# A GNN chain: neighbour product in the last norm's pass, gathered rows split for two fp32r products

**Profiler page.** How to read it: one execution, slowest core, us unless ns; L and a number is a source line. 1 busy time by engine, 2 the same in 40 slices (tenths; PEclk the granted TensorE clock), 3 DMA queues, 4 the chain that set the end, 5 groups by cost and what they waited for, 6 DMA issues and landing times.

```text
span 4044.5 us, 50240 instructions
## 1 busy us (share of the span) xinstructions
PE 3721.0 (92%) x16481; PEld 2769.3 (68%) x16481; DVE 2709.5 (67%) x5366; ACT 2001.1 (49%) x3200; POOL 1508.8 (37%) x1787
## 2 busy tenths in 40 slices
PE   6899977999999989898899889999999996789999
PEld 5677765777777765686488568877767771157777
DVE  7656545999999978645844887755556665532776
ACT  4666664565565547545744667742222222223332
POOL 3443103566566546102500532222225556642222
PEclk9999988999999999999999989999999995579999
DMA  3233212222222227223222346643335554443222
GB/s 112 78 101 110 98 72 93 89 85 92 85 89 91 83 82 257 97 99 101 67 94 98 99 135 217 217 140 99 97 114 163 159 158 138 135 151 129 97 98 94
DMA packets 262774, 466.52 MB, mean 115 GB/s; under 512 B 64491, under 2 KB 64747, under 8 KB 262515
## 3 DMA queue, kind: packets, MB, share of 16 engines
q1 hardware_dynamic: 201074, 349.85, 25.6%
q0 software_dynamic: 61440, 113.43, 10.3%
HBM read 298.20 MB, written 248.79 MB: 135 GB/s over the span
## 4 chain that ended last, share of the span: by engine, by line
PE 76%; DVE 7%; issue 5%; ACT 4%; DMA 4%; POOL 2%; POOLq 0%; DVEq 0%; ACTq 0%; SPq 0%
PE acc L617 17%; PE acc L619 17%; PE acc L618 17%; PE yps L1372 9%; PE tps L624 7%; DMA rr<-table,slot_src 3%; PE acc L1314 2%; DVE st_all L1471 1%; DVE kept L1380 1%; POOL rr L609 1%; PE yps L624 1%; PE acc L624 1%; ACT rows L755 1%; PE acc L794 1%; PE acc L796 1%
## 5 line engine op out<-in xcount | busy, mean ns | idle before, releaser
L617 PE MATMUL acc<-w_hi,kz_lo 128*128 128x512 f32 x2056 | 840.8, 409 | 29.9 <-DVE kz_lo L1390 28.0
L619 PE MATMUL acc<-w_hi,kz_hi 128*128 128x512 f32 x2056 | 809.8, 394 | 0.0
L618 PE MATMUL acc<-w_lo,kz_hi 128*128 128x512 f32 x2056 | 805.4, 392 | 0.0
L1372 PE MATMUL yps<-rr,sel 128*128 128x512 f32 x1106 | 668.3, 691 | 131.5 <-DMA rr<-table,slot_src 110.4
L609 POOL DMA_INDIRECT rr<-table,slot_src x395 | 408.4, 1034 | 860.8 <-issue 591.9
L1395 ACT ACTIVATE kz_hi<-tps 128x512 fp32r<-128x512 f32 x356 | 213.0, 599 | 847.2 <-PE tps L624 847.1
L1380 DVE SCALAR_TENSOR_TENSOR kept<-yps,dinv,kept 128x512 f32<-128x512 f32 x474 | 355.3, 750 | 393.7 <-PE yps L1372 393.5
L617 PEld LDWEIGHTS acc<-w_hi,kz_lo 128*128 128x128 f32 x2056 | 389.5, 189 | 100.9 <-issue 27.4
L619 PEld LDWEIGHTS acc<-w_hi,kz_hi 128*128 128x128 f32 x2056 | 388.8, 189 | 87.7
L618 PEld LDWEIGHTS acc<-w_lo,kz_hi 128*128 128x128 f32 x2056 | 390.6, 190 | 72.9 <-issue 0.2
L1372 PEld LDWEIGHTS yps<-rr,sel 128*128 128x128 f32 x1106 | 202.2, 208 | 303.2 <-DMA rr<-table,slot_src 240.0
(11 more groups left out here) (242 smaller groups left out, 8156.8 us busy)
## 6 DMA issues: line engine op xcount, KB each, us to landing
table<-tb SPq DMA_DIRECT2D x356, 256.0 KB, 3.2
table<-kept SPq DMA_DIRECT2D x158, 256.0 KB, 2.0
x_d<-y_buf SPq DMA_DIRECT2D x79, 256.0 KB, 3.4
table<-tb_buf SPq DMA_DIRECT2D x79, 256.0 KB, 3.5
kept<-table SPq DMA_DIRECT2D x79, 256.0 KB, 4.3
rr<-x_d SPq DMA_DIRECT2D x79, 256.0 KB, 2.9
x_d<-kept SPq DMA_DIRECT2D x79, 256.0 KB, 3.2
x_in<-x_d SPq DMA_DIRECT2D x79, 256.0 KB, 2.9
```

Source lines behind the costliest of these rows:

```text
L617: pe.matmul(y, lo[:, cs], wh[:, w_at + c, :], start=open_ and c == 0, stop=False)
L618: pe.matmul(y, hi[:, cs], wl[:, w_at + c, :], start=False, stop=False)
L619: last = pe.matmul(y, hi[:, cs], wh[:, w_at + c, :], start=False, stop=close and c == KC - 1)
L1372: pe.matmul(yps[t % 2][:, :], sel[:, t % 2, :], rr5[:, t % 5, :] if agg else rr[:, t % 3, :], start=True, stop=True)\
```

**Old kernel.**

- median of 3 runs: 4042.26 us (4041.48 to 4042.71)
- profiled execution: own time, span: 4046.18 us, 4044.5 us
- busy: PE, DVE, ACT, POOL: 92%, 67%, 49%, 37%
- GCN 2, stretch 2677 to 3002 us: PE, DVE busy: 323.41, 175.55 us
- GCN 3, stretch 3009 to 3334 us: PE, DVE, POOL busy: 322.81, 207.64, 179.20 us
- last norm, stretch 3342 to 3568 us: PE, DVE busy, PE clock: 159.63, 132.99 us, 0.52
- SAGE edges, stretch 3578 to 3710 us: PE busy: 130.72 us
- SAGE nodes, stretch 3714 to 4044 us: PE, DVE busy: 324.11, 224.65 us
- mean of one, last norm: mix, statistics, sel: 751, 683, 276 ns

**Reference program.**

```python
def gcn(x, W, b):                       # layer 2 is three of these, relu between them
    h = x @ W
    return seg(h[row] * norm[:, None], col) + b      # self loops among the edges
# layer 3 (SAGE)
neigh = seg(feature[src], dst)
hk_neigh = neigh / maximum(degs, 1.0)[:, None]
hk = concatenate([feature, hk_neigh], -1) @ W + b
return relu(hk)
```

**Patch.** In GCN 2, GCN 3, the last norm and SAGE nodes, each gathered tile is split into fp32r parts `rr_hi` (ScalarE) and `rr_lo` (VectorE, over `rr` in place), and the sum is two fp32r products. The last norm's pass also turns its tile and applies the neighbour half of W to it, and writes that to the table; the edge pass is gone. In SAGE nodes the own product, scaled by the degree, and the sum share one accumulator. `rr_hi` and `x2_in` lie where `raw` lies, and `x2_in` has two buffers.

```diff
-        x2_in = sb("x2_in", [P, 4, D], F32, raw_area)
+        rr_hi = sb("rr_hi", [P, 2, D], F32R, raw_area)
+        x2_in = sb("x2_in", [P, 2, D], F32, raw_area)
...
+        def rows_hi(act, p_, t):
+            act.wait_ge(*at_dma(p_ + "kg", t, 3))
+            if t >= 2:
+                act.wait_ge(*at(p_ + "ks", t - 1))
+            nc.scalar.activation(rr_hi[:, t % 2, :], rr[:, t % 3, :], ACT.Copy).then_inc(S(p_ + "rhi"), 1)
+        def rows_lo(dve, p_, t):
+            dve.wait_ge(*at(p_ + "rhi", t + 1))
+            dve.tensor_tensor(rr_lo[:, t % 3, :], rr[:, t % 3, :], rr_hi[:, t % 2, :].bitcast(F32), ALU.subtract)\
+                .then_inc(S(p_ + "rlo"), 1)
         def summed(pe, p_, t, evicted):
...
+                pe.wait_ge(*at(p_ + "rlo", t + 1))
+                pe.matmul(y, sel_r[:, t % 2, :], rr_lo[:, t % 3, :], start=True, stop=False)
+                pe.matmul(y, sel_r[:, t % 2, :], rr_hi[:, t % 2, :], start=False, stop=True).then_inc(S(p_ + "ks"), 1)
...
         def gcn_sync(sp, p_):
...
-                if p_ == "G3" and t + 4 < NT:
+                if p_ == "G3" and t + 2 < NT:
                     sp.wait_ge(*at("G3kow", t + 1))
-                    sp.dma_start(x2_in[:, t % 4, :], rows_of(x2_d, t + 4)).then_inc(S(f"G3xl2{t % 4}"), 16)
+                    sp.dma_start(x2_in[:, t % 2, :], rows_of(x2_d, t + 2)).then_inc(S(f"G3xl2{t % 2}"), 16)
         def gcn_pool(pool, p_, is_crowded):
...
             for t in range(-3, NT):
                 if t + 3 < NT:
                     wide_gather(pool, p_, t + 3, end, col)
                 if p_ == "G3" and t >= 0:
...
-                    pool.wait_ge(*at_dma("G3xl2", t, 4))
+                    pool.wait_ge(*at_dma("G3xl2", t, 2))
                     pool.tensor_tensor(r, r, b_row[:, :], ALU.add).then_inc(S("G3xb"), 1)
         def gcn_scalar(act, p_):
...
                 if t >= 1:
                     table_out(act, p_, t - 1)
+                if 4 <= t + 4 < NT:
+                    rows_hi(act, p_, t + 4)
         def gcn_vector(dve, p_, is_crowded):
...
+            for t in range(-1, NT + 1):
+                if t + 1 < NT:
                     split_z_lo(dve, p_, t + 1, tps[(t + 1) % 2][:, :], clip=True)
+                if 2 <= t + 3 < NT + 1 and t + 2 < NT and t >= 0:
+                    mix(dve, p_, t + 2)
+                if 4 <= t + 4 < NT:
+                    select(dve, p_, t + 4)
+                    rows_lo(dve, p_, t + 4)
                 if t >= 1:
                     if p_ == "G3":
                         dve.wait_ge(*at("G3xb", t))
-                        own_out(dve, p_, t - 1, x2_in[:, (t - 1) % 4, :])
+                        own_out(dve, p_, t - 1, x2_in[:, (t - 1) % 2, :])
...
         def last_norm_vector(dve, is_crowded):
...
+            for t in range(-4, NT):
+                if 1 <= t + 5 < NT:
+                    rows_lo(dve, "G4", t + 5)
+                if 0 <= t + 1 < NT:
+                    split_z_lo(dve, "G4", t + 1, tps[(t + 1) % 2][:, :])
+                n, i = t + 4, t % 2
+                if n < NT:
+                    mix(dve, "G4", n)
+                if 2 <= n + 2 < NT:
+                    select(dve, "G4", n + 2)
...
         def last_norm_tensor(pe, is_crowded):
...
             for t in range(NT):
-                summed(pe, "G4", t, "kmix")
+                if t + 1 < NT:
+                    last_norm_turn(pe, t + 1)
+                dense(pe, "G4", t, ("ktb",))
+                if t + 4 < NT:
+                    summed(pe, "G4", t + 4, "kmix")
```

More of the change, by code:

```diff
@@ L64, in build @@
                    "back": "w3mm", "h": "lnh", "gh": "lnh", "zh_hi": "zhi", "kzhi": "zhi", "zu_hi": "hi1",
-                   "kap": "hi1", "zp_hi": "hi2", "kscale": "hi2", "nm": "m1", "kev": "m2", "ntb": "mout",
+                   "kap": "hi1", "zp_hi": "hi2", "kscale": "hi2", "rhi": "hi2", "rlo": "lo2", "scaled": "nx", "nm": "m1", "kev": "m2", "ntb": "mout",
                    "ktb": "mout", "zh_lo": "zlo", "kzlo": "zlo", "zu_lo": "lo1", "kow": "lo1", "zp_lo": "lo2",
@@ L121, in build @@
         slot_src_b = sb("slot_src_b", [P, NTT], I32)
-        slot_edge = sb("slot_edge", [P, NTT], I32)
         slot_node = sb("slot_node", [P, NTT])
@@ L126, in build @@
         rdeg = sb("rdeg", [P, NTT])
+        degm = sb("degm", [P, NTT])
         minus_half = sb("minus_half", [P, 8])
@@ L159, in build @@
         dst_col = sb("dst_col", [P, ET], I32, first)
+        slot_edge = sb("slot_edge", [P, NTT], I32, first)
         lane = sb("lane", [P, 1], I32, first)
@@ L236, in build @@
         raw_area = ExitStack()
[L237 to L240, removed]
-        x2_in = sb("x2_in", [P, 4, D], F32, raw_area)
+        rr_hi = sb("rr_hi", [P, 2, D], F32R, raw_area)
+        half_area = ExitStack()
+        hf_buf = sb("hf_buf", [P, 2, D], F32, half_area)
+        half_area.close()
+        x2_in = sb("x2_in", [P, 2, D], F32, raw_area)
         raw_area.close()
@@ L251, in build @@
         rows_area.close()
+        rows_area = ExitStack()
+        rr_lo = sb("rr_lo", [P, 3, D], F32R, rows_area)
+        rows_area.close()
         rr = sb("rr", [P, 3, D])
+        rows_area = ExitStack()
+        o_buf = sb("o_buf", [P, 2, D], F32, rows_area)
+        rows_area.close()
         tb = sb("tb", [P, 2, D])
+        rows_area = ExitStack()
+        sel_r = sb("sel_r", [P, 2, P], F32R, rows_area)
+        rows_area.close()
         sel = sb("sel", [P, 2, P])
@@ L293, in build @@
             plan(w_, "wlo", KC)
-        for w_ in ("G1", "G2", "G3", "SE", "F"):
+        for w_ in ("G1", "G2", "G3", "G4", "F"):
             plan(w_, "wl", 16)
@@ L338, in build @@
                 plan(p_, name, NT)
-        plan_ring("G3", "xl2", NT, 4)
+        plan_ring("G3", "xl2", NT, 2)
         plan("G3", "xb", NT)
         plan_ring("G4", "kput", NT, 2)
-        for name, total in (("ln_k", NT), ("ln_ko", 2 * NT), ("pow_k", 2 * NT), ("gh", NT)):
+        for name, total in (("ln_k", NT), ("ln_ko", 2 * NT), ("pow_k", 2 * NT), ("gh", NT), ("kt", NT), ("kzhi", NT),
+                            ("kzlo", NT), ("kmm", NT), ("ktb", NT)):
             plan("G4", name, total)
[L344 to L347, removed]
+        for p_ in ("G2", "G3", "G4", "F"):
+            plan(p_, "rhi", NT)
+            plan(p_, "rlo", NT)
         plan_ring("F", "kg", NT, 3)
+        plan("F", "scaled", 2)
         plan_ring("F", "oput", NT, 2)
-        for name in ("ksel", "ks", "gh", "kt", "kzhi", "kzlo", "kmm", "fw", "fy", "fo"):
+        for name in ("ksel", "ks", "gh", "kt", "kzhi", "kzlo", "kmm", "fw", "fo"):
             plan("F", name, NT)
@@ L485, in positions_vector @@
             dve.tensor_scalar(deg1[:, :], degree[:, :], 1.0, None, ALU.add).then_inc(s_dinv, 1)
-            dve.tensor_scalar(rdeg[:, :], degree[:, :], 1.0, None, ALU.max).then_inc(s_dinv, 1)
+            dve.tensor_scalar(degm[:, :], degree[:, :], 1.0, None, ALU.max).then_inc(s_dinv, 1)
             dve.wait_ge(s_dinv, 2)
-            dve.reciprocal(rdeg[:, :], rdeg[:, :]).then_inc(s_dinv, 1)
+            dve.reciprocal(rdeg[:, :], degm[:, :]).then_inc(s_dinv, 1)
             dve.wait_ge(s_count, 1)
@@ L1350, in wide_gather @@
             if t >= 3:
-                pool.wait_ge(*at(p_ + ("kt" if p_ == "SE" else "ks"), t - 2))
+                pool.wait_ge(*at(p_ + "ks", t - 2))
             take(pool, rr[:, t % 3, :], table[0:end, :], col[:, t:t + 1]).then_inc(S(f"{p_}kg{t % 3}"), 16)
@@ L1361, in select @@
                 dve.wait_ge(*at(p_ + "ks", t - 1))
-            dve.tensor_scalar(sel[:, t % 2, :], iota_row[:, :], slot_node[:, t:t + 1], None, ALU.is_equal)\
-                .then_inc(S(p_ + "ksel"), 1)
+            dve.tensor_scalar((sel if p_ in ("A0", "A1", "A2") else sel_r)[:, t % 2, :], iota_row[:, :],
+                              slot_node[:, t:t + 1], None, ALU.is_equal).then_inc(S(p_ + "ksel"), 1)
+        def rows_hi(act, p_, t):
[7 more added lines that the diff above has]
+                .then_inc(S(p_ + "rlo"), 1)
         def summed(pe, p_, t, evicted):
-            agg = p_ in ("A0", "A1", "A2")
-            pe.wait_ge(*at_dma(p_ + "kg", t, 5 if agg else 3))
+            y = yps[t % 2][:, :]
             pe.wait_ge(*at(p_ + "ksel", t + 1))
@@ L1371, in summed @@
                 pe.wait_ge(*at(p_ + evicted, t - 1))
-            pe.matmul(yps[t % 2][:, :], sel[:, t % 2, :], rr5[:, t % 5, :] if agg else rr[:, t % 3, :],
-                      start=True, stop=True)\
-                .then_inc(S(p_ + "ks"), 1)
+            if p_ in ("A0", "A1", "A2"):
+                pe.wait_ge(*at_dma(p_ + "kg", t, 5))
+                pe.matmul(y, sel[:, t % 2, :], rr5[:, t % 5, :], start=True, stop=True).then_inc(S(p_ + "ks"), 1)
+            else:
+                pe.wait_ge(*at(p_ + "rlo", t + 1))
+                pe.matmul(y, sel_r[:, t % 2, :], rr_lo[:, t % 3, :], start=True, stop=False)
```

(139 more changed lines are left out.)

**Predicted.** The prediction took a once-per-tile loop of waits in the third GCN pass, about 10.4 us per tile, as decisive: +484 - 28 - 28 - 30 = +398, so 4440 us, range 4365 to 4520 us.

**After the run.** Run time went up by 7.8%.

| | before | after |
|---|---|---|
| median of 4 runs | 4042.49 us (4041.48 to 4047.54) | 4357.68 us (4352.7 to 4360.92) |
| ratio | | 1.0776, 95% interval 1.0761 to 1.0791 |
| span of the profiled execution | 4044.5 us | 4353.3 us |

The kernel became 7.8% slower. The forecast was 4440 us, 4365 to 4520: the right direction, with the time 7 us under the range.

The account below looks back on a forecast made before the run.

Parts of the forecast that it names:

- The ring: Third GCN pass: load, addition, gather, both splits and output form one loop turning once per tile; slower at chance 0.94.
- the ring's length: Third GCN pass: load 2.9, gather 4.0, addition 1.29, handoff 0.16, copy 0.60, subtraction 0.68, output 0.74: about 10.4 us per tile.
- the term of +484 us: Third GCN pass: 10.4 us per tile against 4.06 adds 474 us over 75 tiles, about 484 with its start.
- the forecast +398: Whole kernel: +484 third GCN pass, -28 second GCN pass, -28 last pass, -30 last norm with edge pass gone.
- The mis-sized term: Third GCN pass: the gather takes 4.0 us from issue to landing, a duration taken from the old profile.
- The other steps together: Third GCN pass, loop without gather: load 2.9, addition 1.29, handoff 0.16, copy 0.60, subtraction about 0.68, output 0.74 us.
- the 75 counted: Third GCN pass: the number of tiles over which the slow loop was taken to add its 474 us.
- the chance that gathers land sooner: Third GCN pass: loads and gathers may land sooner where fewer are in flight; named beside the range 4365 to 4520 us.
- The last norm: Merged last norm pass: VectorE's copies and statistics make about 4 us per tile, some 350 us against 380: gain 30.
- The two other passes: Second GCN pass and last pass: TensorE sets the pace; 33 us saved in each, about 28 after a longer start.
- The sum of neighbour rows: Dense passes on TensorE: fp32 sum 0.86 us, fp32r product about 0.22; two save 0.42 us of the 4.06 us tile.

**Why the prediction was right in direction and missed its range.**

**The main cause, shown.** The change closed a ring of waits in the third GCN pass that turns once per tile: load of an x2 tile, GpSimd's bias addition, the next gather behind it, ScalarE's copy, VectorE's subtraction, the output that frees the x2 buffer, and the next load. A turn took 9.77 us where the pass had run at 4.02 us per tile, and the pass went from 331.5 to 752.1 us, +420.6. The two buffers alone do not do this: with two x2 buffers and nothing else changed in the old kernel the pass ran at 5.99 us per tile (+148 us in the total). The work of the split does not either, for the loss went with the split and both buffers left in place, by reordering calls: with the addition moved behind two more gathers the pass ran at 4.16 us per tile and the kernel took 3949.4 us against 4051.3 before; with the output ahead of the subtraction, a swap of two VectorE calls, it took 4044.1, 314 less than the changed kernel. Each of these was run once, and each difference named is over 100 us. The new order with four x2 buffers was not run.

**The ring, right.** The forecast read it off the program, from the order of calls on three engines and one buffer count, and no row of the old trace showed it: there, by the program's order, the same ring spanned more tiles.

**The step that failed: the ring's length, "about 10.4 us per tile", and with it the term of +484 us.** It measured 9.77, and the third GCN pass lost 421 us: 63 of the 89 us between the forecast +398 and the measured +309 of the spans. The mis-sized term is the gather: 4.0 us from issue to landing came from the old pass; in the slow pass it landed in 3.3. The other steps together came out 0.1 us longer than forecast. Over 73 turns the difference of 0.63 us is 46 us; most of the other 17 is that the ring turned some two times less than the 75 counted. In the slow pass the ring keeps the gather and the load apart (one gather issued at 3309.05 us was copied at 3312.33, and the next load began at 3314.38); that this is why it landed sooner fits the runs but was not tested by itself. The forecast named the chance that gathers land sooner, but left the old duration in the sum and gave the range too little room below.

**The last norm, mis-sized too.** The forecast had VectorE set about 4 us per tile in the merged pass. Its table writes come every 3.78 us (from 3756.7 to 4051.6 us in the trace), and in that stretch TensorE is busy nearly throughout and VectorE is not (columns: stretch, length, then PE, PEld, DVE, ACT, POOL busy, PE clock, DMA share, GB/s):

```profile
3756.70:4051.60 294.90, 290.15 (x1381) 232.35 (x1379) 231.43 (x518) 174.55 (x302) 166.80 (x221) 1.00 0.32 104
```

So TensorE set that pace, and the two old passes' 377.6 us became 325.4: a gain of 52 and not 30, another 22 of the 89 us. The last 4 lie ahead of the second GCN pass, where the forecast counted nothing.

**The two other passes, right.** A gain of 28 us each was forecast; 23.7 and 31.9 were measured. The sum of neighbour rows fell from 0.86 to 0.46 us of TensorE, as forecast (0.44), 0.40 x 79 = 32 us. GCN 2 gave 8 of these back, about 5 at its start: there the first sum waits for the split of the weights and for both halves of the split of its rows, and the first dense product began 15.6 us after the first gather, not 10.4.

**The clock did not do it.** TensorE's granted clock fell to 0.73 in the slow pass, a mix of 1.2 and 2.4 GHz, after it had begun to wait between tiles: from 3010 to 3020 us it was busy for 4.3 of 10 us at 0.98, in the next 10 us the clock was 0.67. In the trace no step of the ring waits for TensorE, and at 5.45 us per tile, with the output moved, the stretch had 0.92 again.

**What to carry to other kernels.**

When a buffer ring is made smaller, write down for each engine what its in-order program puts between the release of a buffer and the next use of it, and count how many tiles the resulting ring of waits spans; its length over that count is a floor of the pace, and no busy time shows it. Two moves, one on VectorE's order and one on a buffer count, multiplied here: over three tiles the ring left the pass at 4.16 us per tile, over two at 5.5 to 6.0, over one at 9.5. Do not take the durations of such a ring from the old pass without room on both sides: in the slow pass the gather landed in 3.3 us and not in 4.0. And look at the pace along the pass, not only at its mean: with the addition moved behind two more gathers, the pass ran at TensorE's 3.63 us per tile until one gather came 2.2 us late, and at 4.46 from there on.

**What the runs showed of the hardware.**

The gather of 128 rows landed in 3.3 us at 69 GB/s in the pass, 3.9 to 4.0 at 160 and 4.5 at 156; but also 4.5 at 111 GB/s, with one gather more ahead, and 3.3 at 119, with the output ahead of the subtraction. Within the run with one gather more ahead it landed in 3.3 us while the core moved 135 GB/s, and later in 4.8 at 100 GB/s; the x2 loads went from 2.9 to 4.1 us with it. So the mean rate does not set it. Which transfers are in flight together may; no run was made to test that.

In all six kernels one gather in the third GCN pass, that of the same tile (number 34, counted from 0), was issued 2.1 to 2.2 us after GpSimd's addition before it, where 0.16 is usual. What held it up is not shown. Four of the six kept their pace behind it; the two with gathers moved ahead ran slower from there on.

The subtraction of two SBUF tiles took 0.69 us alone and up to 1.69 us when GpSimd's addition of 1.26 us, which reads SBUF too, had begun just before it. The Trainium skill (page "SBUF — State Buffer", section "Summary: rules for kernel authors") says that when a VectorE instruction has two SBUF inputs while a GpSimd one reads SBUF, the second to issue is fully blocked until the first finishes. The trace nearly agrees: begun 0.13 us after the addition, the subtraction ended 0.56 us after the addition's end, a little less than its own 0.69 us.
